# A chunked scan kernel: u widened by transfers with four banks for side products, and half of the last pass within the steps of the recurrence

**Profiler page.** The page is one execution under the profiler, slowest core; times in us unless marked ns, Lnnn a source line. Parts: engine busy times, 40 slices in busy tenths (PEclk is TensorE's granted clock), DMA queues, the critical chain, the costliest instruction groups (busy, mean ns, idle before and its releaser), DMA issues. The chain is left out here.

```text
span 2278.0 us, 24816 instructions
## 1 busy us (share of the span) xinstructions
PE 1851.8 (81%) x6578; PEld 889.4 (39%) x6578; DVE 1987.9 (87%) x1977; ACT 1414.0 (62%) x2154; POOL 1504.2 (66%) x1190
## 2 busy tenths in 40 slices
PE   5797769789897889789887898878896898777794
PEld 2343323334443344334433344333433344233484
DVE  0799999989998899888998899988999899998655
ACT  3666656658665676757666576747767476655421
POOL 0667777867776687776767677766877677775400
PEclk9798989899998999989998999989998899977897
DMA  3223232523324242423334243242324232244242
GB/s 118 76 70 97 69 107 56 156 66 121 92 71 150 77 125 82 145 82 94 82 107 137 65 144 86 79 134 89 104 81 153 66 80 70 47 127 157 80 123 93
DMA packets 107527, 225.47 MB, mean 99 GB/s; under 512 B 10286, under 2 KB 30510, under 8 KB 105596
## 3 DMA queue, kind: packets, MB, share of 16 engines
q1 hardware_dynamic: 107388, 223.87, 33.9%
HBM read 131.03 MB, written 25.69 MB: 69 GB/s over the span
## 5 line engine op out<-in xcount | busy, mean ns | idle before, releaser
L1350 DVE TENSOR_TENSOR_SCAN ring<-PA,carry,bx 128x512 f32<-128x512 f32 x1024 | 1258.3, 1269 | 94.5 <-ACT PA L1254 84.2
L1648 POOL TENSOR_TENSOR ring<-ring,crep 128x1024 f32<-128x1024 f32 x512 | 1208.8, 2361 | 40.9
L1254 ACT ACTIVATE PA<-dx,acol 128x512 f32<-128x512 f32 x1024 | 690.4, 687 | 530.7 <-DVE ring L1350 477.6
L1338 DVE TENSOR_TENSOR bx<-UX,brep 128x1024 f32<-128x1024 f32 x512 | 617.2, 1207 | 90.2 <-PE UX L885 70.3
L1645 POOL COPY carry<-ring 128x2 f32<-128x2 f32 x512 | 108.8, 212 | 457.9 <-DVE ring L1350 454.2
L885 PE MATMUL UX<-u,sel 128*128 128x512 f32 x512 | 285.4, 642 | 51.1 <-POOL u L1636 38.0
L897 PE MATMUL PY<-ring,gather 128*32 128x512 f32 x2048 | 268.3, 646 | 52.7 <-POOL ring L1648 52.7
L792 PE MATMUL PD<-xc,cdiag 128*128 128x512 f32 x512 | 258.9, 637 | 43.5 <-ACT xc L1165 34.0
L792 PE MATMUL PD<-xT,w 128*128 128x512 f32 x352 | 167.4, 608 | 15.7 <-ACT gb L1208 8.5
L803 PE MATMUL PD<-w,hid 128*128 128x256 f32 x704 | 175.5, 385 | 0.0
L792 PEld LDWEIGHTS PD<-xc,cdiag 128*128 128x128 f32 x512 | 102.2, 205 | 186.9 <-issue 186.9
(11 more groups left out here) (148 smaller groups left out, 1686.8 us busy)
## 6 DMA issues: line engine op xcount, KB each, us to landing
dx<-delta SPq DMA_DIRECT2D x256, 256.0 KB, 4.2
brep<-bc_d SPq DMA_DIRECT2D x64, 256.0 KB, 3.8
crep<-bc_d SPq DMA_DIRECT2D x64, 256.0 KB, 3.6
cdiag<-in_cdiag SPq DMA_DIRECT2D x14, 1024.0 KB, 6.0
p<-in_L_attn_x SPq DMA_DIRECT2D x16, 512.0 KB, 5.0
w<-in_h1w SPq DMA_DIRECT2D x16, 512.0 KB, 4.4
w<-in_h2w SPq DMA_DIRECT2D x16, 512.0 KB, 5.4
winx<-in_winT SPq DMA_DIRECT2D x14, 512.0 KB, 4.7
```

What stands on the lines that cost most here:

```text
L1254: act.activation(PA[:, g % 3, :], dx[:, k % 3, :], ACT.Exp, scale=acol[:, layer(s), i:i + 1]).then_inc(S["a_ok"], 1)
L1338: dve.tensor_tensor(bx[:, pair % 3], UX[:, k % 2, :].unsqueeze(1).broadcast_to([P, 2, TC]), brep[:, h:h + 2, :], ALU.mult).then_inc(S["bx_ ...
L1350: dve.tensor_tensor_scan(ring[:, g % RING, :], PA[:, g % 3, :], bx[:, g // 2 % 3, g % 2, :], carry[:, layer(s), i:i + 1], ALU.mult, ALU.ad ...
L1648: pool.tensor_tensor(ring[:, g:g + 2, :], ring[:, g:g + 2, :], crep[:, h:h + 2, :], ALU.mult).then_inc(S["mul"], 1)
```

**Timings so far.**

| what | value |
|---|---|
| time, median of 3 (lowest, highest) | 2279.67 us (2274.05, 2279.93) |
| profiled execution, its own time | 2279.78 us |
| its span in the profile | 2278.0 us |
| VectorE busy, all | 1987.9 us, 87% |
| TensorE busy, all | 1851.8 us, 81% |
| ScalarE / GpSimd busy | 1414.0 / 1504.2 us |
| the scan, L1350, VectorE x1024 | 1258.3 us, 1269 ns each |
| the spread of u, L885, TensorE x512 instructions | 285.4 us, 642 ns each |
| its weight loads, x512 | 97.1 us |
| dx<-delta, spread by transfer, x256, 256 KB each | 4.2 us from issue to landing (median) |
| DMA engines, mean busy share | 34%, 99 GB/s |
| last product by C ends, first recurrence step starts, its last tanh ends, span ends | 2138.3, 2162.4, 2246.1, 2278.0 us |
| wait of VectorE for the first spread of u | 40.9 us |

**Computes.**

```python
xn = layernorm(x)
for i in range(2):                          # two Mamba layers, ED = 512, 16 states
    ...                                     # rms norm, in-projection to xc and z
    xc = silu(conv(xc, 4 taps) + conv_b)
    dt, Bm, Cm = split(xc @ Wx.T, [64, 16, 16])
    delta = softplus(dt @ Wdt.T + bdt)
    deltaA = exp(delta * A)                 # per channel and state
    BX = (delta * xc) * Bm                  # u = delta * xc
    hs = scan(h[t] = deltaA[t] * h[t-1] + BX[t])
    y = sum over states(hs * Cm) + Dp * xc
    xm = xm + (y * silu(z)) @ Wout.T        # xm starts as xn
x = x + xm * silu(ffn(xn))                  # one expert, 256 -> 512 -> 256
xn2 = layernorm(x)
h[t] = tanh(xn2[t] @ Wi.T + bi + h[t-1] @ Wh.T + bh)
out = x + h * silu(experts(xn2))            # 8 experts by position, 256 -> 1024 -> 256
```

**Patch.**

1. u is spread to 128 partitions by a DMA transfer from the SBUF tile u into a new SBUF tile uw of two buffers (as dx is from delta) and no longer by TensorE with a selection matrix into two PSUM banks. The two banks go to the jobs: four banks in place of two, and the plan gives more room per step and a lag of 4 in place of 3 before an eviction.
2. The recurrence's sums use banks of PA and PY. The states are stored such that the states of steps 16 to 31 of each segment are apart from 0 to 15, and loads and stores go by these halves. The last pass over the upper half runs within the 16 repeated steps; the lower half follows the last step, and the comparison comes after it. The sequential branch, if taken, repeats the last pass for all.
3. One expert product (h2b, second half, of the last chunk but one) moves from the last unit's steps to behind the last out-projection; its silu uses tanh within the recurrence. ddiag is loaded by layer.

```diff
-                + [(("h1", post, m), 2, 44) for m in range(4, 8)] + [(("h2b", post, h), 6, 50) for h in range(2)])
+                + [(("h1", post, m), 2, 44) for m in range(4, 8)] + [(("h2b", post, 0), 6, 50)])
...
-ACT_LAG = 3
+ACT_LAG = 4
...
-EPILOGUE = ([("out", NU - 1, h) for h in range(2)] + [("tr2", NCH - 1, d) for d in range(DT)]
+EPILOGUE = ([("out", NU - 1, h) for h in range(2)] + [("h2b", NCH - 2, 1)] + [("tr2", NCH - 1, d) for d in range(DT)]
             + [("wi", NCH - 1, m) for m in range(DT)] + [("h1", NCH - 1, m) for m in range(MH)])
...
-BANKS = 2
+BANKS = 4
...
         return 0.1
     if step % 16 == 1:
         return 1.7
-    return 1.1 if step % 16 in (3, 12) else 1.2 if step % 4 == 3 else 2.1
+    return 1.1 if step % 16 == 12 else 2.0
...
+            uw = sb(st, "uw", [P, 2, TC])
...
         PD = psum("PD", [P, BANKS, TC])
-        UX = psum("UX", [P, 2, TC])
...
+        def step_bank(n):
+
+            return (PA[:, 2, 0:DT * NSEG], PY[:, 0:DT * NSEG])[n % 2]
...
+        def by_step(x, c, a):
+
+            return x[c * TC:(c + 1) * TC, :].rearrange("(k a j b) d -> a j k (b d)", a=2, b=2, j=SEGL // NT)[a]
+
+        def place(j):
+
+            return 2 * (j // 16) + j % 2, j % 16 // 2
...
+            def widen_u(k):
+                s, ct = divmod(k, NCT)
+                et, q = divmod(ct, 4)
+                wait(sp, "u_ok", ET * s + et + 1)
+                wait(sp, "bx_ok", 2 * (k - 1))
+                sp.dma_start(uw[:, k % 2, :], u[CH * q:CH * q + CH, et % 2, :].unsqueeze(1).broadcast_to([CH, SG, TC])).then_inc(uw_in[k % 2], 16)
...
             widen_delta(0)
+            widen_u(0)
             widen_delta(1)
+            widen_u(1)
             for s in range(NU):
                 upto = pace(beside(s))
                 for ct in range(NCT):
                     upto(4 * ct + 3)
                     if NCT * s + ct + 2 < NCT * NU:
                         widen_delta(NCT * s + ct + 2)
+                        if ct == NCT - 1:
+                            for h in range(2):
+                                load_b(s + 1, h)
+                        widen_u(NCT * s + ct + 2)
                 if s + 1 < NU:
                     for h in range(2):
-                        load_b(s + 1, h)
...
+                        load_ddiag(s + 1)
+                upto(NG)
...
-            store_g2(last - 1)
             wait(sp, "mul", NP * NU)
             wait(sp, "keep", NP * NU)
             wait(sp, "gate", ET * NU)
             sp.wait_ge(x2_out, 16 * last)
-            for c in range(4):
-                load_back(x2a, x2_d, c)
+            for c in range(last):
+                load_back(x2a, x2_d, c, 1, back_hi)
             store_x2(last)
-            for c in range(4, last):
-                load_back(x2a, x2_d, c)
+            load_h2(last, 0)
+            store_g2(last - 1)
+            for c in range(last):
+                load_back(x2a, x2_d, c, 0, back_lo)
             load_h1(last, 1)
             sp.wait_ge(g2_out, 16 * last)
-            for c in range(4):
-                load_back(g2a, g2_d, c)
+            for c in range(last):
+                load_back(g2a, g2_d, c, 1, back_hi)
             sp.wait_ge(x2_out, 16 * NCH)
-            load_back(x2a, x2_d, last)
+            for h in range(2):
+                load_back(x2a, x2_d, last, h, back_last)
             load_h2(last, 1)
-            for c in range(4, last):
-                load_back(g2a, g2_d, c)
+            for c in range(last):
+                load_back(g2a, g2_d, c, 0, back_lo)
             sp.wait_ge(last_g2, 2)
             sp.dma_start(rows(g2_d[last * TC:NCH * TC, :]), gb[:]).then_inc(g2_out, 16)
+
+            def store(c, a, ready, count):
+                sp.wait_ge(ready, count)
+                sp.dma_start(by_step(out[0], c, a), fin_part(c, a)).then_inc(stored, 16)
+
             sp.wait_ge(g2_out, 16 * NCH)
-            load_back(g2a, g2_d, last)
+            for h in (1, 0):
+                load_back(g2a, g2_d, last, h, back_last)
             for c in range(NCH):
-                sp.wait_ge(fin_ok, c + 1)
-                sp.dma_start(by_step(out[0], c), fin[c]).then_inc(stored, 16)
...
+                store(c, 1, hi_ok, c + 1)
+            for c in range(NCH):
+                store(c, 0, fin_ok, c + 1)
+            sp.wait_ge(flag_ok, 2)
+            differs = sp.value_load(flag[0:1, 0:1])
+            sp.wait_ge(stored, 16 * 2 * NCH)
...
-                et, q = divmod(ct, 4)
-                wait(pe, "u_ok", ET * s + et + 1)
-                wait(pe, "bx_ok", 2 * (k - 1))
-                pe.matmul(UX[:, k % 2, :], sel[:, q, :], u[:, et % 2, :], start=True, stop=True).then_inc(S["ux_ok"], 1)
-
...
-                if step % 4 == 3:
-                    k = NCT * s + step // 4 + 2
-                    if k < NCT * NU:
-                        widen_u(k)
...
+            straight(job(-1, ("h2b", last - 1, 1)))
...
+            def turn_back(bank, c, a, d):
+
+                for b in range(2):
+                    mm = pe.transpose(bank[:, b * DM + d * P:b * DM + (d + 1) * P], hs[:, c, d, 2 * a + b].rearrange("p j k -> p (j k)"), ident[:])
+                return mm
...
+                    if d == 0:
+                        if c >= 2:
+                            pe.wait_ge(hi_mul, c - 1)
+                        elif c == 0:
+                            all_taken(pe, [("h1", last, m) for m in range(MH)])
+                    mm = turn_back(PD[:, c % 2], c, 1, d)
+                    if d == DT - 1:
+                        mm.then_inc(hi_tr, 1)
+
+            pe.wait_ge(rnn_tanh, RNN_STEPS)
+            pe.wait_ge(half_ok, 2)
+            for c in range(NCH):
+                if c < 2:
+                    pe.wait_ge(hi_mul, NCH - 1 + c)
+                elif c >= 4:
+                    pe.wait_ge(fin_mul, c - 3)
+                for d in range(DT):
+                    mm = turn_back((PD[:, 0], PD[:, 1], PA[:, 0], PA[:, 1])[c % 4], c, 0, d)
+                mm.then_inc(fin_tr, 1)
+            pe.wait_ge(rnn_tanh, RNN_STEPS + 1)
             pe.wait_ge(flag_ok, 1)
             pe.matmul(PY[0:1, 0:1], nmet[:], onec[:], start=True, stop=True).then_inc(rnn_sum, 1)
             pe.wait_ge(flag_ok, 2)
...
+            evict(("h2b", last - 1, 1))
...
                     dst = hver[:].rearrange("p m (c k) -> p m c k", k=SPC)
                 act.activation(dst, sums, ACT.Tanh).then_inc(rnn_tanh, 1)
+                if n == 0:
+                    all_taken(act, [("h2b", last - 1, 1)])
...
+                    act.activation(flat(zs[:, 2:4, :]), flat(gb[:]), ACT.Tanh).then_inc(late_tanh, 1)
...
                     dve.wait_ge(brep_in[p], 32 * (s + 1))
-                wait(dve, "ux_ok", k + 1)
+                dve.wait_ge(uw_in[k % 2], 16 * (k // 2 + 1))
                 wait(dve, "scan", 2 * pair - 4)
                 h = 2 * (p % 2)
-                dve.tensor_tensor(bx[:, pair % 3], UX[:, k % 2, :].unsqueeze(1).broadcast_to([P, 2, TC]), brep[:, h:h + 2, :],
+                dve.tensor_tensor(bx[:, pair % 3], uw[:, k % 2, :].unsqueeze(1).broadcast_to([P, 2, TC]), brep[:, h:h + 2, :],
                                   ALU.mult).then_inc(S["bx_ok"], 1)
...
+            def finish(c, a, bank, mul, ok, n):
+                dve.tensor_tensor(fin_part(c, a), bank, flat(g2a[:, c, 2 * a:2 * a + 2]), ALU.mult).then_inc(mul, 1)
+                dve.wait_ge(mul, n)
+                dve.tensor_tensor(fin_part(c, a), fin_part(c, a), flat(x2a[:, c, 2 * a:2 * a + 2]), ALU.add).then_inc(ok, 1)
+
+            def high_half(c):
+                if c == 0:
+                    dve.wait_ge(back_hi, 2 * 16 * last)
+                    dve.wait_ge(x2_out, 16 * NCH)
+                    dve.wait_ge(h2_done, MH)
+                if c == last:
+                    dve.wait_ge(back_last, 4 * 16)
+                dve.wait_ge(hi_tr, c + 1)
+                finish(c, 1, PD[:, c % 2], hi_mul, hi_ok, c + 1)
 
...
+                    dve.wait_ge(late_tanh, 1)
+                    dve.scalar_tensor_tensor(out=flat(gb[:]), in0=flat(zs[:, 2:4, :]), scalar=1.0, in1=flat(gb[:]), op0=ALU.add,
+                                             op1=ALU.mult).then_inc(S["g2_ok"], 1)
+                if n == LAST_HALF - 2:
...
                     last_silu(1)
+                if n >= SEGL and (n - SEGL) % DT == 0 and n < RNN_STEPS - 1:
+                    high_half((n - SEGL) // DT)
                 if n == SEGL - 2:
                     dve.wait_ge(rnn_tanh, SEGL)
                     dve.tensor_copy(hprev[:, :, 1:].rearrange("p m (c k) -> p m c k", k=SPC), state(hs, SEGL - 1)).then_inc(shift_ok, 1)
+            high_half(last)
+            dve.wait_ge(back_lo, 2 * 16 * last)
+            for c in range(NCH):
+                dve.wait_ge(fin_tr, c + 1)
+                finish(c, 0, (PD[:, 0], PD[:, 1], PA[:, 0], PA[:, 1])[c % 4], fin_mul, fin_ok, c + 1)
...
                 wait(pool, "xc_ok", s + 1)
```

(128 more changed lines are left out.)

59 lines of the change are left out of this document (29 added, 30 removed).

**Outcome.** The kernel now needs 6.7% more time.

The kernel takes 2431.99 us (median of 4 runs, 2431.66 to 2432.21) where it took 2279.8 us before (median of 4, 2274.05 to 2281.18): 1.0673 times as long, 95% interval 1.0654 to 1.0691. It is slower by 152 us. The profiled execution spans 2430.3 us.

The account below looks back on a forecast made before the run. The prediction took VectorE, busy over nine tenths of the time in the units, as the bound. It summed 2280 - 20 + 18 - 9 = 2269 us, went lower to 2265 us for a shorter chain to u, range 2235 to 2298 us.

Parts of the forecast that it names:

- the multiply itself should stay as it is: In the units, VectorE's multiply by B keeps its time: 1207 ns with a PSUM operand, 1204 ns for a like SBUF product.
- The price of the late u: At the start of units, transfers landing later than TensorE's product add 15 us, plus 3 us at the very first spread.
- 20 us of gain on the exps: In the units, four banks save 20 us of the 78.6 us in which scans waited for ScalarE's exps.
- The tail: After the units, changes to the last pass, comparison and last stores, less a loss in the recurrence, save 9 us net.
- 8.5 + 3 + 2 = 13.5 us: Tail savings: 8.5 us from half the last pass moved into repeated steps, 3 us comparison moved, 2 us smaller last stores.
- 3 us of loss on the repeated steps: In the recurrence, more bytes queued ahead of the expert's weights and transposes added to each repeated step give 3 us back.
- a wait that the recurrence keeps: In the recurrence, the 15.39 us wait for the second half of the expert's weights stays, with somewhat more bytes queued ahead.
- The strongest way to the slower side: Nearly every unit waits uw's full landing, 16 times 3.5 us = 56 us, with little won on exps: 2310 us.

**Why the prediction was wrong.**

The main cause of the measured 152 us is that the multiply by B now has both inputs in SBUF, and such a product on VectorE and the work of GpSimd exclude each other. With only that operand changed in the kernel before, the kernel took 2398.94 us in place of 2279.35 us; with the operand back in PSUM and everything else of the change kept (at three banks) it took 2293.57 us in place of 2454.06 us.

Four steps lead from the kernel before to the changed one. The new tail alone took off 19.5 us (2279.35 to 2259.81 us). The spread by transfer with a third bank and the new plan, but with one operand of the multiply still in PSUM, cost 33.8 us (to 2293.57 us). The second SBUF operand cost 160.5 us (to 2454.06 us). The fourth bank took off 22.1 us (to 2431.99 us).

**The step that failed: "the multiply itself should stay as it is".** The prediction compared a mean of 1207 ns with one PSUM input with a mean of 1204 ns of a product p<-p from SBUF alone, and concluded that the place of the operand costs nothing. It was 396 ns a piece, 202.6 us in all. The row was right and was read too narrowly. None of its 7 executions, nor of the 7 of a like product, lasted over 1212 ns: in all 14 no GpSimd instruction was running when they started, VectorE came first, and GpSimd paid. The timeline of the kernel before shows the price on the other engine:

```profile
466.10 0.19 POOL L1645 COPY carry<-ring 128x2 f32<-128x2 f32 x1 [0.85 <-DVE ring L1350]
...
466.36 2.36 POOL L1648 TENSOR_TENSOR ring<-ring,crep 128x1024 f32<-128x1024 f32 x1
466.53 1.22 DVE L1338 TENSOR_TENSOR bx<-UX,brep 128x1024 f32<-128x1024 f32 x1
...
470.03 1.20 DVE L1424 TENSOR_TENSOR p<-p 128x1024 f32<-128x1024 f32 x1
470.18 1.10 POOL L1645 COPY carry<-ring 128x2 f32<-128x2 f32 x1 [1.45 <-DVE ring L1350]
```

At 466.53 us bx, with its PSUM input, starts within a GpSimd product and takes 1.22 us: no exclusion. At 470.03 us the product of two SBUF tiles starts, and the copy of 128x2 elements that GpSimd starts 0.15 us later takes 1.10 us where the one at 466.10 us took 0.19 us. All 14 copies that start within such a product of two SBUF tiles last 1096 to 1099 ns. The other 498 last at most 210 ns, and 326 of them start within a bx, which has one input in PSUM. So the mere presence of a VectorE product does not slow the copy; the second SBUF input does. In the changed kernel the median of that copy is 1160 ns, and the longest bx, which came second behind a product by C, took 3342 ns.

This is the rule of the Trainium skill, "SBUF — State Buffer", section "Who interferes with whom": "A DVE instruction with two SBUF inputs contends with a GpSimd instruction that reads SBUF", the second to issue being blocked until the first is done. The traces agree: 3.26 us for a bx behind a running product, 1.10 us for the blocked copy, and 1264 ns for the scan, which has one large SBUF input and did not slow.

**The price of the late u: +18 us in the sum.** The prediction added 15 us for u arriving late in 9 units and 3 us at the start, as a transfer lands 4.2 us after its issue where TensorE's product took 0.64 us (a spread is two such instructions, 1.02 us in the timeline at 465.84 us, so the added time per spread was even put too high). With bx reading one PSUM operand (of constants) beside all transfers, three banks and the new tail, the kernel took 2293.57 us; with the spread by TensorE, two banks and the new tail it took 2259.81 us. So the spread by transfer cost 33.8 us with the exclusion out of the way, although a third bank came with it. The prediction had a loss here too, but set 20 us of gain on the exps against it. The waits for exps did fall in the changed kernel, 84.2 to 28.3 us, but in the kernel before with only the operand moved they fell to 48.2 us as well, with two banks: a slower VectorE hides them. In the first of the two runs just named (one PSUM operand) they were 43.6 us, 40 us under the 83.6 us of the second; but its scans waited 30.2 us for TensorE's sums in place of 6.7 us, and bx sat idle 165.3 us in place of 95.6 us. So the size of the waits for u was the term set too low, and the lighter TensorE, at a mean granted clock of 0.862 in place of 0.911, did not make up for it. In the changed kernel itself the very first wait for the spread grew from 40.9 to 45.0 us, near the 3 us forecast, and the later ones from 29.4 to 84.6 us. One of these is in the last unit, where the spread stands behind seven loads of the recurrence's inputs in the one queue. The timeline of the changed kernel (start us, us; SPq rows are the issues of transfers, and the bracket is the idle time before):

```profile
2248.72 3.81 SPq L634 DMA_DIRECT2D xi<-xi_d  x7
...
2252.64 0.55 SPq L488 DMA_DIRECT2D dx<-delta  x1
...
2253.31 0.55 SPq L495 DMA_DIRECT2D uw<-u  x1
...
2265.36 0.69 ACT L1327 ACTIVATE PA<-dx,acol 128x512 f32<-128x512 f32 x1 [9.79 <-DMA dx<-delta]
...
2266.02 1.23 DVE L1419 TENSOR_TENSOR bx<-uw,brep 128x1024 f32<-128x1024 f32 x1 [12.35 <-DMA uw<-u]
```

The spread issued at 2253.31 us, 256 KB, lands 12.7 us later, and VectorE sits idle 12.35 us. Not all of this came with the change. The kernel before has the same seven loads, with dx behind them:

```profile
2100.80 1.30 ACT L1254 ACTIVATE PA<-dx,acol 128x512 f32<-128x512 f32 x2 [11.09 <-DMA dx<-delta]
...
2101.52 2.46 DVE L1350 TENSOR_TENSOR_SCAN ring<-PA,carry,bx 128x512 f32<-128x512 f32 x2 [7.12 <-ACT PA L1254]
```

There VectorE sat idle 7.12 us for an exp that waited for dx, so about 5 us came with the change at this place, by the difference of the two idle times.

**The tail: -9 us predicted, -20.8 us in the trace, and -19.5 us (2259.81 against 2279.35 us) with the change to the tail alone.** After the last tanh the prediction had 8.5 + 3 + 2 = 13.5 us, and 14.0 us were measured (31.9 to 17.9). The two other stretches were mis-sized. It put 3 us of loss on the repeated steps; they took 0.6 us less in all, and a repeated step took 1.70 us against 1.69 us, so the transposes and the VectorE operations fit into the gaps of the chain. And it had nothing for the stretch ahead of the steps, which went from 24.1 to 17.9 us: VectorE's last product with the gate waited 4.95 us for TensorE's sums in place of 8.74 us, and the other 2.4 us came between the norm and the first step. The shorter gate wait belongs to the new tail, as it is 4.95 us with the change to the tail alone too; that it comes from the expert product moved behind the out-projection is likely and was not tried by itself. The 2.4 us go with TensorE's clock: its transposes and the products for the recurrence's inputs stand there, and the eight products took, before and after,

```profile
2155.62 5.43 PE L792 MATMUL PD<-xT,wiT 128*128 128x512 f32 x8 [0.90 <-DVE xT L1528]
...
2324.24 3.67 PE L839 MATMUL PD<-xT,wiT 128*128 128x512 f32 x8 [0.90 <-ACT xT L1237]
```

at a mean granted clock of 0.67 in that stretch before (2152.0 to 2162.4 us), so for a part of it on the lower of its two levels, and of 1.00 after (2321.5 to 2329.2 us), all on the upper one. With the change to the tail alone the same products took 5.34 us at 0.79, and its whole tail 120.2 us in place of 118.9 us. So this part of the gain is not sure to come with the edit.

One reading was also mistaken, without weight in the sum: a piece of 15.39 us "DMA w<-in_h2w" at 2191.60 us in the chain that ended last was taken for a wait that the recurrence keeps. The chain follows the transfer's flight back; TensorE worked on beside it, as this window of the kernel before shows (us; busy us and instructions of TensorE, weight loads, VectorE, ScalarE, GpSimd; clock, DMA share, GB/s):

```profile
2180.00:2220.00 40.00, 39.13 (x251) 32.91 (x250) 21.99 (x43) 11.04 (x27) 0.00 (x0) 1.00 0.49 124
```

It was busy 39.13 of those 40 us.

**The strongest way to the slower side** was named as the landing of uw at each unit, 2310 us. With the 9 us of the tail put back it stands for about 39 us in the units, and the run without the exclusion shows 33.8 us for the spread by transfer with three banks. So that size was near, but it was the lesser of the two causes: the second SBUF operand cost 160.5 us, and no way to the slower side in the prediction had it.

**What to carry to other kernels.**

Before an operand of a VectorE product moves from PSUM to SBUF, look at what GpSimd does beside it: in these runs the two went side by side with one PSUM input (1203 to 1207 ns), and took turns with two SBUF inputs (1567 to 1644 ns). The mean of a like operation does not have to show this; look at its neighbours on the other engine, and at the maximum of short operations. And when an engine off the critical path is relieved (here TensorE, by 182 us), ask first which wait of the bound engine it ended last; here the exps that it was to bring earlier were worth less than what the transfers cost. The tail's half of the change was good by itself, 2259.81 us, and was hidden by the other half: two changes in one kernel are to be timed apart.

**What the runs showed of the hardware that was not expected.**

- A VectorE product of 128x1024 float32 from two SBUF tiles took 1.20 us when it came first and up to 3.34 us when it came behind a GpSimd product of 2.34 us; with one input in PSUM it never took over 1.23 us in the kernel before.
- The exclusion also hits tiny operations: a GpSimd copy of 128x2 elements went from 0.19 to 1.10 us, and the mean of GpSimd's power of 128x4 elements, in the changed kernel, from 1018 to 1840 ns.
- GpSimd's total rose from 1504.2 to 1919.8 us busy for the same work; a busy time of that kind holds waiting, and is no measure of load.
